# The self term's product moved from VectorE to GpSimd in the node stage of a two-layer graph network

## The edit

GpSimd multiplies `xpt` by the self weights in place, as the first stage of its turn and over the whole tile of 128x1024. VectorE adds `xpt` and `g0` in one operation; it waits for GpSimd's semaphore in place of the load's.

```diff
+                    def weigh_self(t, s, m):
+                        s2, m2, s3, m3 = slots(s, m)
+                        if isinstance(t, int) and t == 0:
+                            order.wait(S["z"], 1)
+                        order.wait(s_ld[s3], 32 * m3 + 32)
+                        nc.gpsimd.tensor_tensor(xpt[:, s3].rearrange("p (h c) -> p h c", h=H),
+                                                xpt[:, s3].rearrange("p (h c) -> p h c", h=H),
+                                                bc(sw[:, bass.ds(t, 1), :].rearrange("p a h -> p (a h)").unsqueeze(2),
+                                                   [P, H, C]), ALU.mult).then_inc(S["xs"], 1)
-                    pipelined(pool, NT, [(3, store_x1), (6, store_xl)], AHEAD, 6)
+                    pipelined(pool, NT, [(0, weigh_self), (3, store_x1), (6, store_xl)], AHEAD, 6)
...
                         dve.wait_ge(S["y0"], t + 1)
-                        dve.wait_ge(s_ld[s3], 32 * m3 + 32)
-                        for h in range(H):
-                            cols = slice(h * C, (h + 1) * C)
-                            last = nc.vector.scalar_tensor_tensor(
-                                out=y[:, s3, cols], in0=xpt[:, s3, cols],
-                                scalar=sw[:, bass.ds(t, 1), h:h + 1].rearrange("p a n -> p (a n)"),
-                                in1=g0[:, s3, cols], op0=ALU.mult, op1=ALU.add)
-                        linkB(last)
+                        dve.wait_ge(S["xs"], t + 1)
+                        linkB(nc.vector.tensor_tensor(y[:, s3], xpt[:, s3], g0[:, s3], ALU.add))
```

More of the change, by code:

```diff
@@ L1344, in gnn_kernel @@
             att_relu = sb("att_relu", [P, HID])
-            names = "ldw clr zt z wd y0 B mv sd D rs x1 E sr rr tr xT hp hd ht hT lr xlr sf att".split()
+            names = "ldw clr zt z xs wd y0 B mv sd D rs x1 E sr rr tr xT hp hd ht hT lr xlr sf att".split()
             S = {n: sem("n_" + n) for n in names}
```

## What the kernel has to compute

```python
xp = (x @ W).reshape(N, 4, 256)
# attention over the edges and over each node's self loop, softmax by target node
out = segment_sum(xp[src] * alpha[:, :, None], dst)   # src, dst include the loops
x1 = layernorm(x + relu(out.reshape(N, 1024) + bias))
# second layer starts with: rms norm of x1, @ W_down (1024x256), @ Wl, @ Wr
```

## The kernel as it stood

| | |
|---|---|
| time, median of three | 2273.53 us |
| profiled execution, time | 2270.12 us |
| its span | 2268.4 us |
| VectorE busy | 1637.5 us, 72% |
| TensorE busy | 1834.3 us, 81% |
| GpSimd busy | 1320.0 us, 58% |
| mean granted TensorE clock | 0.956 |
| first and last start of the self term (line 1555, x100) | 1094.8 and 1268.8 us |
| DMA rate from 1164 to 1252 us | 307 GB/s |

### Profiler output for the unedited kernel

One profiled execution on the slowest core, in us unless ns is written; L12 is line 12 of the kernel. 1 busy time (PEld: TensorE's weight loads), 2 busy tenths in 40 slices (PEclk: granted clock), 3 DMA queues, 4 the chain that ended last, 5 costly groups with the idle time before them and its releaser, 6 DMA issues. The chain is left out here.

```text
span 2268.4 us, 50800 instructions
## 1 busy us (share of the span) xinstructions
PE 1834.3 (81%) x10899; PEld 1227.2 (54%) x10900; DVE 1637.5 (72%) x4159; ACT 862.9 (38%) x2922; POOL 1320.0 (58%) x1375
## 2 busy tenths in 40 slices
PE   4899999968888888888499667777777745899696
PEld 3544444436666666666477545555555534666442
DVE  6477777676766666666799566666666677999987
ACT  3200000237777777777477330000000004555364
POOL 1477777117777777776111287777777733666600
PEclk9999999979999999999799879999999977999898
DMA  8333433219999999999999369888888845777377
GB/s 338 88 95 88 102 88 94 61 68 359 358 356 365 357 356 355 360 360 344 280 325 304 124 183 252 229 241 250 230 241 246 235 123 201 252 252 254 132 216 223
DMA packets 253701, 532.17 MB, mean 235 GB/s; under 512 B 50182, under 2 KB 145423, under 8 KB 253575
## 3 DMA queue, kind: packets, MB, share of 16 engines
q0 software_dynamic: 95376, 276.01, 37.1%
q1 hardware_dynamic: 120934, 221.11, 29.4%
q10 hardware_dynamic: 37296, 33.96, 6.4%
HBM read 441.40 MB, written 102.49 MB: 240 GB/s over the span
## 5 line engine op out<-in xcount | busy, mean ns | idle before, releaser
L1249 ACT ACTIVATE wone<-onehot,w 128x64 f32<-128x64 f32 x1760 | 432.2, 334 | 145.3 <-DVE onehot L1295 143.2
L157 POOL DMA_INDIRECT acc<-xl_table,csrc x392 | 401.7, 1025 | 124.4 <-issue 104.5
L1266 PE MATMUL banks<-w_sb,wone 128*64 128x256 f32 x2368 | 319.0, 396 | 73.7 <-DMA w_sb<-xp_table,isrc 39.8
L972 PE MATMUL banks<-w_sb,acc 128*128 128x512 f32 x768 | 355.6, 607 | 0.0
L157 POOL DMA_INDIRECT w_sb<-xp_table,isrc x296 | 295.2, 997 | 90.1 <-issue 57.6
L1291 DVE TENSOR_TENSOR acc<-banks,acc 128x512 f32 x440 | 304.5, 692 | 0.3 <-issue 0.3
L157 POOL DMA_INDIRECT ga<-a_src_table,csrc x240 | 241.5, 1006 | 92.7 <-issue 69.9
L1727 PE MATMUL banks<-xr_parts,onehot_t 128*128 x1320 | 187.8, 286 | 128.6 <-issue 102.2
L1755 DVE SCALAR_TENSOR_TENSOR prod<-banks,att_relu 128x1024 f32<-128x1024 f32 x110 | 134.7, 1225 | 164.4 <-ACT w L1691 161.1
L1859 PE MATMUL banks<-msg,onehot 128*128 128x265 f32 x880 | 214.9, 397 | 37.8 <-DVE acc L1882 18.3
L1727 PEld LDWEIGHTS banks<-xr_parts,onehot_t 128*128 128x128 bf16 x1320 | 127.2, 96 | 212.3 <-issue 172.9
(11 more groups left out here) (324 smaller groups left out, 2661.2 us busy)
## 6 DMA issues: line engine op xcount, KB each, us to landing
edge_rows<-acc SPq DMA_DIRECT2D x440, 130.0 KB
rows<-edge_rows SPq DMA_DIRECT2D x55, 1040.0 KB, 4.9
lt_bc<-local_dst ACTq DMA_DIRECT2D x110, 128.0 KB
lt<-local_dst ACTq DMA_DIRECT2D x110, 128.0 KB
xp_table<-xp_st SPq DMA_DIRECT2D x25, 512.0 KB
w<-acc SPq DMA_DIRECT2D x100, 128.0 KB, 3.8
xpt<-xp_table SPq DMA_DIRECT2D x25, 512.0 KB, 5.3
x_table<-y POOLq DMA_DIRECT2D x25, 512.0 KB, 7.2
```

What stands on the lines that cost most here:

```text
L157: return self.pool.indirect_dma_start(out, None, table, bass.IndirectOffsetOnAxis(ap=idx, axis=0), bounds_check=self.bound, oob_is_err=False)
L972: last = nc.tensor.matmul(psum[:, 2 * r + i], xT_all[:, u, k, :], w_sb[:, k, i * 512:(i + 1) * 512], start=(k == 0), stop=(k == KD - 1))
L1249: last = nc.scalar.activation(wone[:, s, j, h, :], onehot[:, s, j, :], ACT.Copy, scale=w9[:, bass.ds(g * U + j, 1), h:h + 1].rearrange("p ...
L1266: nc.tensor.matmul(psum[WN * a:WN * (a + 1), j, k * C:(k + 1) * C], wone[:, s, j, h, :], slots[r][:, j, h * C:(h + 1) * C], start=True, st ...
```

## Forecast, written ahead of the run

The prediction took VectorE to bound the node stage before, and a ring through GpSimd's late store after: 7.5 to 7.6 us a tile against 7.25, 6 to 8 us more over 24 tiles. It gave 2280 us, range 2263 to 2294.

## Timing with the edit

Slower: a run takes 1.2% more time than it did.

The changed kernel took 2299.89 us (median of six runs, 2298.22 to 2308.26) against 2273.87 us for the kernel before beside it. The ratio is 1.0122, 95% interval 1.0104 to 1.0141: slower by 26 us between the medians. The profiled execution of the changed kernel has a span of 2296.0 us at a mean granted clock of 0.957 (before 2268.4 us and 0.956), and in the middle of the node stage TensorE's granted clock was 1.00 in both (1164 to 1252 us before, 1170 to 1260 us after). Over the whole stage it was 0.96 before and 0.94 after, but TensorE's busy time in it rose by 3.0 us only, so the clock is not the main reason.

The account below looks back on a forecast made before the run.

Parts of the forecast that it names:

- VectorE bounds the stage: Node stage, 25 tiles: VectorE was taken as its bound, working through nearly all of one tile's 7.80 us; average 7.25 us.
- VectorE gains 0.45 us a tile: Node stage: four VectorE operations of 1.68 us give way to one of 1.23 us; 11 us in all, if nothing else binds.
- The forecast's own way to a faster kernel: Node stage: transfers land early enough for under 6.8 us a tile, giving 2263 us; chance of faster by over 0.2%: 0.28.
- The product takes 1.9 us and is hidden by itself: Node stage, GpSimd: product of 128x1024 takes 1.9 us, scaled from 2.83 us for 128x1536, hidden but ahead of y's store.
- The ring over three tiles: Node stage: statistics, xin load, product, y's store, combination; 24.8 us for three tiles, 22.3 with shorter landings; 7.5 to 7.6 taken.
- The range: Whole kernel: 2263 to 2294 us around a predicted 2280 us; chance of slower by over 0.2%: 0.52.

## Afterwards

### Why the prediction was wrong

**The measured outcome and its causes.** The kernel became slower by 26 us (1.22%) through two costs of similar size, both from the product on GpSimd. One: while GpSimd's product reads SBUF, VectorE's operations with two SBUF inputs are held. With the same instructions on VectorE and the same order on GpSimd, VectorE was busy for 150.8 us of the stage when GpSimd only wrote (two memsets in place of the product) and for 173.1 us in the changed kernel: 22.3 us of holding, twice the 11 us that the change saved. Two: both stores of GpSimd's queue, that of y and that of xls, stand behind the product in GpSimd's order, and the product waits for the loads of a tile three later than the y to be stored; where VectorE has to wait for that store, a ring of loads, product, store and combination sets the pace. Between the kernel before and the changed one the stage grew by 24.6 us: VectorE's busy time in it by 13.3 us (from 159.8 to 173.1), its idle time by 11.3 us (from 13.0 to 24.3). The three other kernels and the change form a square of ratios to the kernel before:

| | GpSimd only writes (two memsets) | GpSimd's product reads SBUF |
|---|---|---|
| stores first | 0.9992 | 1.0077 |
| product first | 1.0064 | 1.0122 |

The product's reads cost 0.85% with the stores first and 0.58% with the product first; the order costs 0.72% with the memsets and 0.45% with the product, and the latter is not clear of the noise (1.0122 has an interval of 1.0104 to 1.0141). The two costs seem not to add up in full; that a held VectorE gives the ring more time would explain it, but is argued and not shown. Which of them is larger cannot be told: 1.0077 has an interval of 1.0046 to 1.0108 and 1.0064 one of 1.0046 to 1.0082. The memsets, with the wait between them, also last 0.14 us longer than the product.

**VectorE bounds the stage: right for added time, only in part for saved time.** VectorE was busy for 66.3 of 72 us in the middle of the stage of before, and with both stores put ahead of the product, where VectorE waited for no store, the holding made the kernel 0.77% slower. But with neither cost in the way the 0.45 us a tile taken off VectorE shortened the stage by only 0.27 us a tile (7.20 to 6.93, in the profiled runs).

**VectorE gains 0.45 us a tile: right as work, wrong as time.** The one addition took 1.22 us for a forecast of 1.23, and with memsets and the stores first VectorE's busy time fell by 11.1 us for a forecast of 11. Yet the kernel was then only 2.7 us faster, which its interval does not tell from nothing. The forecast's own way to a faster kernel had this gain come through whole, to 2263 us; the median was 2269.1 us.

**The product takes 1.9 us and is hidden by itself: the length was right (median 1.888 us), "hidden by itself" is the step that failed.** The forecast treated GpSimd's work as costless to VectorE unless something waited for it. That left out 22.3 us of holding, and it turns VectorE's gain of 11 us into a loss. The trace of before showed it in the edge stage, where GpSimd's product of 128x1536 runs beside VectorE's comparison of two SBUF arrays of 128x1024 (L1870). In the timeline of before, that comparison takes 1.21 us alone and 1.66 us beside the product, and ends 1.09 us after the product's end at 2004.58 us:

```profile
2001.80 2.78 POOL L1829 TENSOR_TENSOR msg<-rows,w 128x1536 f32<-128x1536 f32 x1 [1.82 <-DMA rows<-edge_rows]
...
2004.01 1.66 DVE L1870 TENSOR_TENSOR onehot<-iotar,ldst 128x1024 f32<-128x1024 f32 x1 [0.16 <-PE banks L1859]
```

Over a stretch of 100 us of that stage its mean was 1497 ns, for 1210 alone. The additions there that take one input from PSUM were never held (415 to 435 ns over all 440). The page "SBUF — State Buffer" of the Trainium skill, section "Who interferes with whom", states the rule: "A DVE instruction with two SBUF inputs contends with a GpSimd instruction that reads SBUF, not with one that only writes it". The runs agree: beside the product an addition of 128x4 was held for up to 1.90 us, and beside memsets the additions kept their own length. A reduction with one input, beside the product, kept its 0.42 us too. Having one input was not enough in every case, though: in the setup, a scaling of 128x256 in place, 0.34 us by itself, lasted 1.44 us beside the product and 1.165 us beside a memset.

**The ring over three tiles: right in its links, too small in its size.** The forecast first summed 24.8 us for three tiles from the landings before, then took 22.3 us because the landings "should shrink", to 6.6 and 6.4 us, for which it had no row, and drew 6 to 8 us net over the stage. The landings did shrink in the median (xin from 8.1 to 5.9 us, the store from 7.4 to 4.8), but a closed stretch of the changed kernel had 7.1 and 8.0 us and needed 24.85 us, about the sum that the forecast had put aside; 0.4 us of it is holding, an addition of 1.63 us for 1.22. With two memsets in place of the product, and the order left as in the change, the kernel was 0.64% slower than before, about 14 us, where the forecast had 6 to 8. How much of that is this ring is open: in that kernel VectorE waited 13.9 us for the store of y, but ScalarE also waited 29.5 us for the store of xls, and no run moved one of the two stores alone.

**The range.** Its upper end of 2294 us was built around the ring alone. With memsets in place of the product, so with the order's cost and without the holding of the additions, the kernel took 2285.13 us, inside the range; the holding, which had no term, carried the time out of it.

### What to carry to other kernels

Before work moves from VectorE to GpSimd, count the VectorE operations that read two SBUF tensors: any of them that meets a GpSimd instruction reading SBUF waits for its end, so the price is up to the whole length of GpSimd's instruction, here 22.3 us in all against 11 saved. Look for it in the trace of before as a VectorE operation whose mean is above its minimum in a stage where GpSimd computes. And work that waits for a load should not stand ahead of a store in the same engine's order: follow the ring from the load through the store to the buffer's next use, with the landing times that the trace has, and don't shorten them on hope.

### What the hardware showed unexpectedly

- The hold goes both ways, and the size of the VectorE operation is no protection: an addition of 128x4, 0.16 us alone, lasted 1.90 us beside a product of 1.89 us. The product itself, 1.89 us in the median, took 2.21 us where it began during a VectorE addition, and up to 2.98 us in the changed kernel.
- A held operation of 1.23 us ended 1.09 us after the recorded end of the product, in two different stages. If it then took its own length, it was let go about 0.14 us ahead of that recorded end, by this estimate; the recorded spans of GpSimd are rough.
- Memsets by GpSimd, 1.9 us a tile, did not hold VectorE's operations with two SBUF inputs: the two large ones stayed at 1222 and 1225 ns in the mean. They did hold the in-place scaling of a 128x256 part of the weights, which has one array as input: 1.165 us for 0.34 by itself, and 1.164 us again with the stores first.
